# Cross attention of a decoder layer: scores with keys on the partitions, sums over keys by GpSimd and a product with ones

**Trace summary.** One profiled execution on the slowest core, in us unless ns is written; L12 is line 12 of the kernel. 1 busy time (PEld: TensorE's weight loads), 2 busy tenths in 40 slices (PEclk: granted clock), 3 DMA queues, 4 the chain that ended last, 5 costly groups with the idle time before them and its releaser, 6 DMA issues.

```text
span 1141.7 us, 27503 instructions
## 1 busy us (share of the span) xinstructions
PE 1099.8 (96%) x8781; PEld 946.0 (83%) x8781; DVE 881.5 (77%) x2789; ACT 735.3 (64%) x1755; POOL 538.2 (47%) x881
## 2 busy tenths in 40 slices
PE   6999988999999999999999999999999999999997
PEld 6888876788887887887888888788888887999997
DVE  7999998877787777777877878877878776655555
ACT  6999997767666766766665775665767565322221
POOL 4666774544564365446456445544644432410101
PEclk9999999999999999999999999999999999999999
DMA  2000011000000000000000000000000003000000
GB/s 93 7 7 11 7 44 37 3 11 1 1 1 11 1 1 11 1 1 11 2 1 1 11 2 1 1 1 2 1 2 1 2 1 91 8 10 6 6 11 11
DMA packets 14684, 12.39 MB, mean 11 GB/s; under 512 B 1360, under 2 KB 13648, under 8 KB 14416
## 3 DMA queue, kind: packets, MB, share of 16 engines
q1 hardware_dynamic: 14128, 10.43, 3.1%
q10 hardware_dynamic: 416, 0.20, 0.1%
HBM read 9.57 MB, written 1.05 MB: 9 GB/s over the span
## 4 chain that ended last, share of the span: by engine, by line
PE 63%; POOL 7%; issue 4%; ACT 1%; DVE 1%; POOLq 0%; DVEq 0%; ACTq 0%
PE ps L1163 12%; PE ps L1152 12%; PE ps L1146 11%; PE ps L1568 5%; POOL xk_parts L890 3%; PE ps L1549 3%; PE ps L1550 3%; PE ps L1551 3%; PE ps L1178 3%; PE ps L1136 2%; PE ps L1137 2%; PE ps L1138 2%; PE ps L1171 2%; PE ps L1118 2%; PE ps L1120 1%
## 5 line engine op out<-in xcount | busy, mean ns | idle before, releaser
L890 POOL TENSOR_TENSOR xk_parts<-k_raw,xk_parts 64x768 fp32r<-64x768 f32 x128 | 236.0, 1844 | 313.2 <-DVE xk_parts L1009 310.5
L1033 DVE CUSTOM_DVE_ANT_0 xmasked<-ps,bar 128x768 f32<-128x768 f32 x256 | 244.2, 954 | 4.3 <-issue 0.6
L946 ACT ACTIVATE xprobs<-xmasked,xlow 128x768 f32<-128x768 f32 x256 | 238.2, 931 | 1.3 <-DVE xlow L1033 1.0
L1146 PE MATMUL ps<-xk_parts,xq_parts 128*128 128x512 f32 (+1 forms) x1024 | 232.7, 349 | 2.8 <-ACT k_raw L926 1.5
L1152 PE MATMUL ps<-ident,xprobs 128*128 128x128 f32 x1536 | 215.1, 276 | 5.6 <-DVE xlow L1033 5.4
L1146 PEld LDWEIGHTS ps<-xk_parts,xq_parts 128*128 128x128 f32 x1024 | 173.7, 189 | 29.0 <-ACT k_raw L926 3.2
L1152 PEld LDWEIGHTS ps<-ident,xprobs 128*128 128x128 f32 x1536 | 168.8, 140 | 15.3 <-DVE xlow L1033 10.2
L1163 PE MATMUL ps<-xprobs_t,xvals 128*64 128x256 f32 x1536 | 179.9, 383 | 1.1 <-issue 1.1
L1163 PEld LDWEIGHTS ps<-xprobs_t,xvals 128*64 128x64 f32 x1536 | 104.8, 137 | 57.9 <-issue 11.9
L1038 DVE COPY xprobs_t<-ps 128x768 f32<-128x768 f32 x128 | 121.6, 950 | 2.0 <-PE ps L1152 2.0
L926 ACT ACTIVATE k_raw<-ps 128x768 f32<-128x768 f32 x64 | 52.0, 812 | 102.5 <-PE ps L1120 89.6
(11 more groups left out here) (246 smaller groups left out, 2531.4 us busy)
## 6 DMA issues: line engine op xcount, KB each, us to landing
ctx_in<-in_ctx SPq DMA_DIRECT2D x8, 256.0 KB, 3.4
w_rest<-in_L_ffn_w SPq DMA_DIRECT2D x2, 768.0 KB, 5.7
raw_kv<-in_L_xattn_Wkv SPq DMA_DIRECT2D x1, 1024.0 KB, 5.3
out<-state SPq DMA_DIRECT2D x8, 128.0 KB, 1.8
x_in<-in_x SPq DMA_DIRECT2D x7, 128.0 KB, 2.1
raw_q<-in_L_xattn_Wq SPq DMA_DIRECT2D x1, 512.0 KB, 6.1
wout<-in_L_xattn_Wout SPq DMA_DIRECT2D x1, 512.0 KB, 3.9
keep_all<-in_mask_BxS_bk SPq DMA_DIRECT2D x1, 512.0 KB, 5.1
```

What stands on the lines that cost most here:

```text
L890: pool.tensor_tensor(k_parts[dst, i // 2 % 2, h, :], k_raw[src, :], k_parts[src, i // 2 % 2, h, :].bitcast(F32), ALU.subtract).then_inc(k_ ...
L946: nc.scalar.activation(probs[:, i % 4, :], masked[:, i % 4, :], ACT.Exp, scale=-1.0, bias=low[:, i % 4:i % 4 + 1], accum_out=sums[:, pair ...
L1033: dve.tensor_tensor_reduce(masked[:, i % 4, :], slot(slots.place("S", b, i), KEYS), bar[:, par, :], 1.0, 3e38, ALU.add, ALU.min, low[:, i ...
L1146: last = nc.tensor.matmul(slot(s, hi - lo, lo), q_parts[:, pair % 2, h, part, t * P:(t + 1) * P], k_parts[:, pair % 2, h, lo:hi], start=pa ...
```

**Timings so far.**

- median of 3 runs: 1143.45 us (1143.21 to 1143.47)
- span of the profiled execution: 1141.7 us
- PE busy: 1099.8 us (96%)
- DVE busy: 881.5 us (77%)
- ACT busy: 735.3 us (64%)
- POOL busy: 538.2 us (47%)
- granted TensorE clock: 0.97 to 1.00 in all stretches looked at
- chain that ended last: PE 63%, POOL 7%, issue 4%

**Computes.**

```python
# x: 8 x 256 x 128, context: 8 x 512 x 128, 16 heads of 64
x = layernorm(x + self_attention(x))          # 16 heads of 8, causal
xn, lat = layer_norm(ctx, g1, b1), layer_norm(x, g2, b2)
q = lat @ Wq                                   # 256 queries
k, v = split(concat([xn, lat], axis=1) @ Wkv)  # 768 keys
weight = einsum('bhld,bhnd->bhln', q * scale, k * scale)
weight = where(concat([mask, ones]), weight, -float_max)
out = einsum('bhln,bhnd->bhld', softmax(weight), v)
x = layernorm(x + out @ Wout)
x = layernorm(x + top_2_of_8_experts(x) + shared_expert(x))
```

**Modification.** Each pair's scores are computed twice. A first pass multiplies only the leading parts of queries and keys (one matmul of 512 and one of 256 columns per unit instead of two of each) and VectorE takes the extreme of each query straight from PSUM. The mask enters this product as a row of the keys against a row of ones. The extremes of a pair are transposed in two blocks and copied into a row of the queries' low part, so that the second product, which has the keys on the partitions and 256 queries of one head as columns, gives scores with the mask and the extreme already in. ScalarE takes the exponential of 1024 columns at a time, and the result goes straight into the product with the values, without a transpose. GpSimd adds the probabilities over the six blocks of keys; a product with ones sums over the partitions; VectorE transposes 32x32 blocks, takes reciprocals and spreads them. Copies of the leading parts to other partitions, and the mask rows, are transfers on SyncE's queue. The projected queries and the transposed extremes use the two product banks. The load of the experts' down weights waits for the end of the last pair.

```diff
-    masked = sb(mem, "xmasked", [P, 4, KEYS])
-    spare = sb(mem, "xspare", [P, 4])
-    low = sb(mem, "xlow", [P, 4])
-    probs = sb(mem, "xprobs", [P, 4, KEYS])
-    sums = sb(mem, "xsums", [P, 4, 2, T])
-    rsum = sb(mem, "xrsum", [P, 2, 2, T])
-    probs_t = sb(mem, "xprobs_t", [P, 4, KT, T, P])
-    rsum_wide = sb(mem, "xrsum_wide", [P, 2, T, 2, XD])
-    rsum_t = sb(mem, "xrsum_t", [P, 2, S])
+    ctx_in, bar, normed, y_hi, y_lo = early.ctx_in, early.bar, early.normed, early.y_hi, early.y_lo
+    y = normed[:, :, :].rearrange("p k d -> p (k d)")
+    vals, moments = early.vals, early.moments
+    keys, q_edge, q_both, q_low = early.keys, early.q_edge, early.q_both, early.q_low
+    probs = sb(mem, "xprobs", [P, 2, PARTS, 2, 2, S])
+    halves = sb(mem, "xhalves", [P, 2, 2, S])
+    totals = sb(mem, "xtotals", [P, 2, S])
+    low = sb(mem, "xlow", [P, 2, T, XD + 1])
+    sums = sb(mem, "xsums", [P, S])
+    rsum = sb(mem, "xrsum", [P, S // 32])
+    rsum_t = sb(mem, "xrsum_t", [P, S])
     heads_t = sb(mem, "xheads_t", [P, PAIRS, S])
+
+    own = (slice(0, XD), slice(XD, P))
+    other = (slice(XD, P), slice(0, XD))
+    first_row = (slice(XD, XD + 1), slice(0, 1))
+    second_row = (slice(XD + 32, XD + 33), slice(32, 33))
...
-        "S": (UNITS, -2.25), "K": (PAIRS, -5.75), "Q": (PAIRS, -7.25), "V": (PAIRS, -4),
-        "R": (PAIRS, 5.25), "PV": (PAIRS, 5), "PT": (UNITS, 0.75), "OUT": (1, 37.75),
+        "K": by_pair(-7.5), "Q": by_pair(-5.9), "S": by_pair(-5.4, -5.25, -3.65, -1.85), "MT": by_pair(-1.05),
+        "ST": by_pair(0, 2.3, 3.45), "V": by_pair(-1), "PV": by_pair(4.85), "SUM": by_pair(4.86), "OUT": (1, 36.3),
         "TC": (1, -13), "TX": (1, -14.5)}, beyond=("TX", "TC"), without=(("TX", 0), ("TC", 0)))
     dve_order = Order(B, UNITS, {
-        "S": (UNITS, -1.75), "Q": (PAIRS, -6), "HI": (XH, -4), "RECIP": (PAIRS, 2.5),
-        "NORM": (PAIRS, 9.25), "PT": (UNITS // 2, 2.25), "OUT": (1, 38.5), "NORMED": (KT, -17.5, 0.5),
-        "BAR": (1, -26), "Y": (1, -11), "TWICE": (XH, -5),
+        "K": by_pair(-6.8, -6.5), "Q": by_pair(-5.4), "S": by_pair(-5.0, -4.8, -3.5, -1.7),
+        "SUMS": by_pair(6.32), "RSUM": by_pair(6.62), "WIDE": by_pair(6.64), "NORM": by_pair(6.66),
+        "OUT": (1, 37), "NORMED": (KT, -17.5, 0.5),
+        "BAR": (1, -12), "Y": (1, -11),
         "STATS": (KT, -32, 0.75), "NORM1": (2, -23.5, 0.75),
         "NORM2": (1, 47), "XHI": (1, 51), "LOGITS": (1, 52)})
     act_order = Order(B, UNITS, {
-        "K": (PAIRS, -5), "Q": (PAIRS, -6.75), "V": (PAIRS, -3.25), "R": (PAIRS, 5.5),
-        "PT": (UNITS // 2, 1.25), "EXP": (UNITS, -1), "TC": (1, -12.5), "TX": (1, -14)}, beyond=("TX",), without=(("TX", 0), ("TC", 0)))
+        "K": by_pair(-7.05), "Q": by_pair(-5.7), "V": by_pair(-0.6), "LOW": by_pair(-0.85),
+        "EXP": by_pair(0.4, 2.7, 3.85), "TC": (1, -12.5), "TX": (1, -14)}, beyond=("TX",), without=(("TX", 0), ("TC", 0)))
     pool_order = Order(B, UNITS, {
-        "LO": (XH, -5.5), "WIDE": (PAIRS, 2.75), "Y": (1, -13), "N1": (5, -30.5, 1), "N2": (5, -24.5, 1),
+        "FOLD": [4 * pair + at for pair in range(PAIRS) for at in (3.1, 4.25, 5.15)],
+        "Y": (1, -10.7), "N1": (5, -30.5, 1), "N2": (5, -24.5, 1),
         "N3": (5, 40, 1), "XLO": (1, 53)})
-    slots = Turns(pe_order, full, SLOTS, 2)
+    sp_order = Order(B, UNITS, {
+        "BARS": [4 * n - 6.6 for n in range(3)], "KEYS": by_pair(-6.3), "QUERIES": by_pair(-4.1),
+        "KEEP": (1, -10), "CTX": (1, -17)})
+    slots = Turns(pe_order, ("TC", "TX", "K", "V", "S", "ST", "OUT"), SLOTS, 2)
...
+            if kind == "AUX" and i == 0:
+                pool.wait_ge(m.self_wide[0], m.self_wide[1] - 1)
+                pool.wait_ge(m.cross_lo, 3 * B)
+                for h in range(2):
+                    for at, part in enumerate((keys[other[h], :, h, EDGE, :], q_edge[other[h], :, h, :],
+                                               q_low[other[h], :, h, :])):
+                        pool.memset(part.bitcast(F32), 0.0).then_inc(zeros_ready, 1)
+                        pool.wait_ge(zeros_ready, 3 * h + at + 1)
+            if kind == "AUX" and i == 1:
+                for h in range(2):
+                    for at, (row, value) in enumerate(((keys[first_row[h], :, h, EDGE, :], -1.0),
+                                                       (q_edge[second_row[h], :, h, :], 1.0),
+                                                       (q_low[second_row[h], :, h, :], 1.0))):
+                        pool.memset(row.bitcast(F32), value).then_inc(rows_ready, 1)
+                        pool.wait_ge(rows_ready, 3 * h + at + 1)
...
-            if kind == "LO":
-                n, h = b * XH + i, i % 2
-                dst, src = ((slice(XD, P), slice(0, XD)), (slice(0, XD), slice(XD, P)))[h]
-                pool.wait_ge(kh_done, n + 1)
-                if n == 0:
-                    pool.wait_ge(*m.self_wide)
-                pool.tensor_tensor(k_parts[dst, i // 2 % 2, h, :], k_raw[src, :],
-                                   k_parts[src, i // 2 % 2, h, :].bitcast(F32), ALU.subtract).then_inc(k_ready, 1)
...
-            if kind == "WIDE":
-                n = b * PAIRS + i
-                pool.wait_ge(rsum_ready, n + 1)
-                wait(pool, full["R"], n - 1)
-                for j in range(T):
-                    last = pool.tensor_tensor(rsum_wide[:, i % 2, j, :, :],
-                                              m.ones[:, 0:P].rearrange("p (a c) -> p a c", c=XD),
-                                              rsum[:, i % 2, :, j:j + 1].broadcast_to([P, 2, XD]), ALU.mult)
-                last.then_inc(wide_ready, 1)
+            if kind == "FOLD":
+                n, step = b * PAIRS + i // 3, i % 3
+                if n == 0 and step == 0:
+                    pool.wait_ge(*m.self_wide)
+                if step == 0:
+                    pool.wait_ge(exp_done, PARTS * n + 2)
+                    pool.tensor_tensor(halves[:, :, :, :], probs[:, n % 2, 0, :, :, :], probs[:, n % 2, 1, :, :, :],
+                                       ALU.add).then_inc(summed_up, 1)
+                if step == 1:
+                    pool.wait_ge(exp_done, PARTS * n + 3)
+                    pool.tensor_tensor(halves[:, :, :, :], halves[:, :, :, :], probs[:, n % 2, 2, :, :, :],
+                                       ALU.add).then_inc(summed_up, 1)
+                if step == 2:
+                    wait(pool, full["SUM"], n)
+                    pool.tensor_tensor(totals[:, :, :], halves[:, :, 0, :], halves[:, :, 1, :],
...
             if kind == "K":
...
+                act.wait_ge(full["K"], n + 1)
+                wait(act, full["ST"], PARTS * (n - 2))
+                for h in range(2):
+                    nc.scalar.activation(keys[own[h], n % 3, h, EDGE, :], slot(slots.place("K", b, i), KEYS)[own[h], :],
+                                         ACT.Copy).then_inc(k_hi_done, 1)
             if kind == "Q":
...
+                act.wait_ge(full["Q"], n + 1)
+                wait(act, full["S"], 4 * (n - 1))
+                wait(act, queries_sent[n % 2], 64 * (n // 2))
+                wait(act, q_lo_done, n - 1)
                 for h in range(2):
...
+                    nc.scalar.activation(q_edge[own[h], n % 2, h, :], ps[own[h], O_BANK + n % 2, 0:S],
                                          ACT.Copy, scale=Q_SCALE).then_inc(q_hi_done, 1)
             if kind == "V":
...
+                act.wait_ge(full["V"], n + 1)
                 wait(act, pv_done, b * PAIRS + i // 2 * 2 - 2)
                 half = slice(i % 2 * (KT // 2), (i % 2 + 1) * (KT // 2))
                 nc.scalar.activation(vals[:, i // 2 % 2, half, :].rearrange("p k c -> p (k c)"),
                                      slot(slots.place("V", b, i), KT // 2 * 4 * XD), ACT.Copy).then_inc(v_ready, 1)
+            if kind == "LOW":
+                act.wait_ge(full["MT"], n + 1)
+                act.wait_ge(rows_ready, 6)
+                wait(act, full["ST"], PARTS * (n - 2))
+                for h in range(2):
+                    nc.scalar.activation(q_low[first_row[h], n % 3, h, :], ps[first_row[h], O_BANK + (n + 1) % 2, 0:S],
+                                         ACT.Copy).then_inc(low_rows, 1)
             if kind == "EXP":
...
+                n, part = b * PAIRS + i // PARTS, i % PARTS
+                act.wait_ge(full["ST"], PARTS * n + part + 1)
+                wait(act, pv_done, n - 1)
+                wait(act, summed_up, 3 * (n - 1))
+                nc.scalar.activation(probs[:, n % 2, part, :, :, :].rearrange("p h j q -> p (h j q)"),
+                                     slot(slots.place("ST", b, i)), ACT.Exp, scale=-1.0).then_inc(exp_done, 1)
...
+            if kind == "K":
+                n, h = b * PAIRS + i // 2, i % 2
+                dve.wait_ge(k_hi_done, 2 * n + h + 1)
+                dve.tensor_tensor(keys[other[h], n % 3, h, BOTH, :], slot(slots.place("K", b, i // 2), KEYS)[own[h], :],
```

(164 more changed lines are left out.)

223 lines of the change are left out of this document (82 added, 141 removed).

**Forecast.** The prediction took TensorE's work to bound the cross stage. From 1143.5 us it took 64 us of TensorE's gain, added 10 us of waits and 8 us at entry and end, and reached about 1097 us, range 1072 to 1132.

**Outcome.** The edit cost 13.1% of the run time.

The kernel became slower: 1292.76 us (median of 4 runs, 1292.46 to 1296.45) against 1143.33 us, ratio 1.1315 (95% interval 1.1299 to 1.1331). The profiled execution took 1296.45 us, with a span of 1294.7 us.

The account below looks back on a forecast made before the run.

Parts of the forecast that it names:

- The premise that TensorE stays the bound: Cross stage: TensorE, busy 105.65 of 107 us in a steady window, bounds it, and the other engines stay below it.
- The waits, put at 0.15 us per pair or 10 us: Ahead of the product with ones: GpSimd's second and third sums, 3.7 us against 2.7 us of values product, cause some waits.
- TensorE's gain of 1.0 us per pair: TensorE per pair of heads: about 5.95 us of steps removed, 4.95 us added; 64 us gained in all.
- VectorE's share: VectorE in the cross stage: loses transpose copies, gets key differences from PSUM; some 8.7 us of a pair of 9.8.
- Entry and end, put at 8 us: Ends of the cross stage: memsets and first transfers, then a longer chain of sums and reciprocals, give back some 8 us.
- The way to the other side: Cross stage: product with ones waits for GpSimd, or slots free late behind VectorE; 1.2 us per pair, 1155 us; slower 0.10.

**Why the prediction was wrong.**

The prediction was 1097 us, from TensorE's work alone; the kernel took 1292.8 us.

**The main cause.** The change turned a stage bound by TensorE's work into one bound by waits that the order of the steps in the engines' static lists makes. A pair took 13.86 us on average instead of 11.88, and TensorE was busy 507 of 600 us in the steady part instead of 592. There are two such waits. In every pair a loop goes through TensorE and VectorE: product with ones, next queries, first scores, then on VectorE their extreme, the steps behind the product with ones with the split of the queries among them, and the extreme of the next first scores, whose PSUM slot the next second scores need. A plain pair, one away from the seams between batches of eight pairs, took 12.09 us, of which TensorE's work is 10.70. And once per batch the product with ones waited up to 6.9 us for GpSimd's totals, 66.7 us in 25 waits in all. Moving only the product with ones and the four VectorE steps behind it to later places, with all work kept, took the kernel from 1292.8 to 1196.6 us, the plain pair to 10.70 us and the waits for the totals to 31.5 us.

**The premise that TensorE stays the bound: wrong.** The prediction added up TensorE's steps alone. That TensorE bounds the stage was taken from the profile before, where the chain in a steady window is TensorE alone. That profile says what bounds the old order of steps; it says nothing about steps that do not exist in it. The diff gave the order: the product with ones stood right behind the values product in TensorE's in-order list, the next queries behind it, VectorE's list had the sums' steps ahead of the extremes, and the transposed extremes, which go over the queries in their PSUM bank, had to wait for the queries' split that reads them. TensorE stood 41.6 us in this wait. The Trainium skill, page "PSUM — Partial Sum Buffer", section "PSUM bank collisions raise a hardware error", says to guard PSUM with semaphores by bank and quadrant and not by address; the kernel has such a wait here, and no run leaves it out.

**The waits, put at 0.15 us per pair or 10 us: the step that failed.** TensorE's waits for GpSimd's totals (66.7 us), for the queries' split (41.6) and for the extreme that frees a slot (26.9) came to 135 us, 2.1 us per pair. The durations in that step were right: GpSimd's sums were forecast at 2.5 + 2.5 + 1.2 us and measured 2.37 + 2.37 + 1.28; the extreme at 0.95 and measured 0.953. Only one wait was costed, that in front of the product with ones, as 3.7 us of sums against 2.7 us of values product. In plain pairs just this wait did not come at all, as TensorE has first scores and keys (about 1.5 us) ahead of the values product. What hangs behind the product with ones was not followed round to the next pair. With GpSimd's sums left out the kernel took 1209.0 us, 84 us less, but a pair still took 12.55 us on average and a plain pair 12.06 against 12.09: that part is VectorE's. Most of the 84 us lie at the batch seams, where GpSimd's normalization steps stand ahead of and between the sums. TensorE waited up to 6.9 us for the total there, and the granted clock was 0.50 in the last 5 us of such a stretch.

**TensorE's gain of 1.0 us per pair: about half of it was there.** With the product late the chain has 10.70 us from queries to queries, against 11.15 us from values product to values product before the change: 0.45 us. The 24 second-score matmuls took the 0.12 us each and the first scores about the 0.35 us per unit that were counted. Too low were steps next to a change of operands: the product with ones 0.58 us and not 0.46, the two transposes of the extremes 0.36 and not 0.24, the first queries matmul 0.32 where it had been 0.12 in the old order. That the new neighbours cause this is a guess from the chain; no run tries it.

**VectorE's share.** The prediction gave VectorE 8.7 us of a pair of 9.8. The work was sized well: 380 of 600 us are 8.8 us of a pair of 13.86. The pair was too short, which fits a stage taken as 243 to 936 us; it had been 11.88 us. This did not decide the outcome, as VectorE's place in the loop did, not its share.

**Entry and end, put at 8 us: 28 us.** Counted from the start of the program, the first product with ones starts 24.4 us later than its counterpart before, the transposes of the first reciprocals; behind the last, 3.7 us are added. GpSimd's twelve memsets, which fill rows of the keys' and queries' tiles at the entry, took 13.7 us, and those of a single partition cost the same 2.01 us as those of 64, with the same 2304 columns. They stood ahead of GpSimd's last step of self attention, for which TensorE waited 9.5 us, and the mask rows then took 3.3 us more. Between 186 and 236 us TensorE was busy 30.9 us instead of 46.3, and its granted clock was 0.74 and 0.77 in the two parts of that stretch. Putting the memsets behind that step gave only 3.5 us.

**The way to the other side was named in half, its size was not.** The prediction's strongest alternative was that the product with ones waits each time for GpSimd, or slots come free late behind VectorE, at 1.2 us per pair and 1155 us. The second half of it happened in every pair, the first in 25 of 64. By its own terms 1.2 us in 64 pairs on top of 1143.5 - 64 us is 1156 us, and 1164 us with the 8 us at the ends. That is within 2% of the kernel before, so no alternative of the prediction reached a clearly slower kernel, to which it gave a chance of 0.10. The real price was 2.8 us per pair over a forecast that had TensorE gain 0.85 us net (13.86 against 11.03).

**Not the cause.** Cutting the transfers between partitions, so that the queue moved 15.91 MB instead of 52.50, left 1293.6 us. Moving the queries' product and splits earlier gave 41 us (1252.1 us), so the queries' leg belongs to the loop but is not the whole of it.

**What stays open.** With the product late the kernel is still 53 us slower than before although a plain pair takes 0.45 us less. Its first values product starts 19 us later (232.5 against 213.4 us), 29 us are lost from there to the last, and 5 behind it. The loss between lies at the batch seams: from one output product to the next a batch takes 100.7 us, where it took 96.7. TensorE waits there for GpSimd's totals (31.5 us in ten waits, 4.4 us once in most batches), for extremes ahead of the second scores (18.2 us) and for key differences (3.6 us), and the granted clock was 0.97 from 300 to 900 us instead of 1.00. These were read from the trace and not taken apart by runs; a kernel with GpSimd's normalization steps out of the way of the sums was not tried. Nor was it tried to move VectorE's four steps without TensorE's product. Moving the queries early on top of the late product cost 13 us (1209.3 us), where a gain had been expected.

**What to carry to other kernels.**

When a change moves a step to another engine, a sum of the bound engine's work is only a lower bound: follow the new results round through each engine's in-order list until the chain meets itself in the next tile, and compare that length with the work. Here TensorE's steps of a plain pair from the second scores to the first scores behind the next queries took 7.8 us and VectorE's leg 4.3 us, 12.1 us together against 10.7 us of work on TensorE; only VectorE's two block transposes (0.44 and 0.46 us) are of a kind that the profile before does not hold. The other way round, over GpSimd, ended in plain pairs just as early as TensorE came to its result; steps of another task in GpSimd's list, once per batch, made it late. So look at the seams on their own. Put the consumer of a slow engine's result as late in the list as buffers allow, and keep what only finishes a tile behind what frees the next one's slot.

**What the runs showed of the hardware.**

A memset on GpSimd of 1 x 2304 elements took 2.01 us, as did one of 64 x 2304: filling single rows costs as much as filling half the partitions. The VectorE block transpose of 128 x 256 elements took 0.44 us out of PSUM and 0.46 us from an operand spread by a stride of zero, and leaving out 36.6 MB of transfers between partitions changed the time by less than a microsecond.
